# Another order of the projection steps, the last batch finished by token tile, and twenty transposes on TensorE ahead of the first products

## The edit

Twenty transposes of the identity are put ahead of the modulation products on TensorE; the identity goes first on SyncE's queue and the first x tiles go to ScalarE's. In the projection steps, statistics, shifts, the first query's split, the gates and the rounding of the rope weights move to other steps, and GpSimd does `rms` ahead of its other work. For the last batch the second feed-forward product runs token tile by token tile; the gate, the router weight, the bias and the residual are combined beforehand, and VectorE finishes and SyncE stores each tile by itself.

```diff
@@ sync
-            load_x(0)
+            sp.dma_start(ident[:, :], ident_in).then_inc(ld_ident, 16)
...
+            for t in range(NT):
+                sp.wait_ge(f_done, B + t)
+                sp.dma_start(out_rows[:, (B - 1) * NT + t, :], f_out[:, 1, t * D:t * D + D]).then_inc(stored[1], 16)
@@ tensor
+            pe.wait_ge(ld_ident, 16)
+            for n in range(20):
+                nc.tensor.transpose(bank[1][:, 0:P], ident[:, :], ident[:, :])
             pe.wait_ge(silu_done, 1)
             pe.wait_ge(ld_mod, 16)
...
+            def down_last():
+
+                b = B - 1
+                pe.wait_ge(f_summed, b)
+                for t in range(NT):
+                    for f in range(NF):
+                        if t == 0:
+                            pe.wait_ge(f_lo, (NF // 2) * b + f // 2 + 1)
+                        a = slice(f * S + t * P, f * S + t * P + P)
+                        done = three(bank[4 + t][:, 0:D], (act_hi[:, a], act_lo[:, a]),
+                                     (w2_hi[:, f * D:f * D + D], w2_lo[:, f * D:f * D + D]), f == 0, f == NF - 1)
+                    done.then_inc(f_half, 1)
@@ vector
+            v.memset(q_lo1[KW1:P, :].bitcast(F32), 0.0)
...
-            v.memset(q_lo1[KW1:P, :].bitcast(F32), 0.0)
             statistics(0)
-            statistics(1)
             shift(0)
             normed(0)
             dve.wait_ge(s_modt, 1)
...
+            statistics(1)
             shift(1)
             normed(1)
             statistics(2)
             shift(2)
             normed(2)
-            statistics(3)
-            shift(3)
             for b in range(B):
-                if b in (5, 9):
+                if b in (1, 5, 9):
                     shift(3 + b // 4)
...
-                if b == 2:
-                    gate_sizes()
-                if b in (3, 4):
-                    statistics(4, b - 3, 2)
-                if b in (7, 8):
-                    statistics(5, b - 7, 2)
-                    split_q(0, b - 7)
+                if b == 0:
+                    statistics(3)
+                if b in (2, 3):
+                    statistics(4, b - 2, 2)
+                if b in (6, 7):
+                    statistics(5, b - 6, 2)
+                if b in (8, 9):
+                    split_q(0, b - 8)
                 if 10 <= b < 14:
                     pe_low(b - 10)
                 rows(b)
-                if b == 2:
+                if b == 11:
+                    gate_sizes()
+                if b == 12:
                     gates()
...
+            def finish_last():
+
+                dve.wait_ge(f_tanh, B)
+                v.tensor_scalar(rout_w[:, 1, :], rout_t[:, 1, :], 1.0, 0.5, ALU.add, ALU.mult).then_inc(f_summed, 1)
+                dve.wait_ge(f_summed, B)
+                dve.wait_ge(ld_modg[1], 16 * (B // 2))
+                for t in range(NT):
+                    last = v.tensor_scalar(f_wg[:, t * D:t * D + D], mod_g[:, 1, :], rout_w[:, 1, t:t + 1], None, ALU.mult)
+                last.then_inc(f_weight, 1)
...
+                v.tensor_tensor(f_rest[:, :], f_bw[:, :], f_sum[:, :], ALU.add).then_inc(f_bias, 1)
...
+                for t in range(NT):
+                    col = slice(t * D, t * D + D)
+                    dve.wait_ge(f_half, t + 1)
+                    v.tensor_tensor(f_mix[:, col], bank[4 + t][:, 0:D], f_wg[:, col], ALU.mult).then_inc(f_scaled_last, 1)
+                    dve.wait_ge(f_scaled_last, t + 1)
+                    v.tensor_tensor(f_out[:, 1, col], f_mix[:, col], f_rest[:, col], ALU.add).then_inc(f_done, 1)
@@ scalar
+            n0, n1 = GROUPS[0]
+            act.dma_start(x_sb[:, n0 * D:n1 * D].rearrange("p (n d) -> p n d", d=D),
+                          x.rearrange("b (t p) d -> p (b t) d", p=P)[:, n0:n1, :]).then_inc(ld_x[0], 16)
...
-                if 10 <= b < 14:
-                    pe_high(b - 10)
+                if 9 <= b < 13:
+                    pe_high(b - 9)
@@ gpsimd
-            for i in range(4):
+            for i in range(3):
                 token_rstd(i)
             rms(0)
             for b in range(B):
+                if b + 1 < B:
+                    rms(b + 1)
                 if b in (1, 2):
                     for n in range(2):
                         scale_kv(2 * (b - 1) + n)
-                if b + 1 < B:
-                    rms(b + 1)
+                if b == 0:
+                    token_rstd(3)
...
-            finish(B - 1, 1, B // 2 - 1)
+            pool.wait_ge(ld_modg[1], 16 * (B // 2))
+            pool.wait_ge(f_summed, B - 1)
+            for t in range(NT):
+                last = g.tensor_tensor(f_gate[:, t * D:t * D + D], h2[:, 1, t * D:t * D + D], mod_g[:, 1, :], ALU.mult)
+            last.then_inc(f_gated, 1)
+            pool.wait_ge(f_gated, B)
+            pool.wait_ge(f_mixed, B - 1)
+            g.tensor_tensor(f_sum[:, :], f_gate[:, :], x_sb[:, (B - 1) * NT * D:B * NT * D], ALU.add).then_inc(f_own, 1)
```

More of the change, by code:

```diff
@@ L202, in adaln_layer @@
         f_out = sb("f_out", [P, 2, NT * D])
+        f_wg = sb("f_wg", [P, NT * D])
+        f_bw = sb("f_bw", [P, NT * D])
+        f_rest = sb("f_rest", [P, NT * D])
         ld_ident = sem("ld_ident")
@@ L299, in adaln_layer @@
         f_mixed = sem("f_mixed")
+        f_half = sem("f_half")
+        f_own = sem("f_own")
+        f_weight = sem("f_weight")
+        f_bias = sem("f_bias")
+        f_scaled_last = sem("f_scaled_last")
         f_gated = sem("f_gated")
@@ L343, in _ @@
         def _(sp):
-            sp.dma_start(ident[:, :], ident_in).then_inc(ld_ident, 16)
             x_rows = x.rearrange("b (t p) d -> p (b t) d", p=P)
@@ L421, in _ @@
             next_h(B - 3, 1)
-            for b in range(B - 4, B):
+            for b in range(B - 4, B - 1):
                 if b < B - 2:
@@ L425, in _ @@
                 store(b, b % 2)
-            for slot in range(2):
-                sp.wait_ge(stored[slot], 16 * (B // 2))
+            for t in range(NT):
+                sp.wait_ge(f_done, B + t)
+                sp.dma_start(out_rows[:, (B - 1) * NT + t, :], f_out[:, 1, t * D:t * D + D]).then_inc(stored[1], 16)
+            sp.wait_ge(stored[0], 16 * (B // 2))
+            sp.wait_ge(stored[1], 16 * (B // 2 - 1 + NT))
         @block.tensor
@@ L713, in _, with down @@
             leave(pe, "tensor")
-            def down(b, slot, first=False, last=False):
+            def down(b, slot, first=False):
                 if not first:
@@ L728, in down @@
                                          (w2_hi[:, f * D:f * D + D], w2_lo[:, f * D:f * D + D]), f == 0, f == NF - 1)
-                    if g == 1 and not last:
+                    if g == 1:
                         turn_h(b + 1, 1 - slot)
@@ L744, in _ @@
             up(B - 1)
-            down(B - 1, 1, last=True)
+            down_last()
         @block.vector
@@ L1131, in mix @@
                 last.then_inc(f_mixed, 1)
+            def finish_last():
[6 more added lines that the diff above has]
+                last.then_inc(f_weight, 1)
+                dve.wait_ge(f_weight, 1)
+                wide = b2_row[:, :].rearrange("p (a d) -> p a d", a=1).broadcast_to([P, NT, D])
+                v.tensor_tensor(f_bw[:, :].rearrange("p (t d) -> p t d", t=NT), f_wg[:, :].rearrange("p (t d) -> p t d", t=NT), wide,
+                                ALU.mult).then_inc(f_bias, 1)
+                dve.wait_ge(f_bias, 1)
+                dve.wait_ge(f_own, 1)
+                v.tensor_tensor(f_rest[:, :], f_bw[:, :], f_sum[:, :], ALU.add).then_inc(f_bias, 1)
+                dve.wait_ge(f_bias, 2)
+                dve.wait_ge(stored[1], 16 * (B // 2 - 1))
+                for t in range(NT):
[4 more added lines that the diff above has]
+                    v.tensor_tensor(f_out[:, 1, col], f_mix[:, col], f_rest[:, col], ALU.add).then_inc(f_done, 1)
             def products(b):
@@ L1170, in _ @@
             feed(B - 1, 1, last=True)
-            mix(B - 1, 1)
+            finish_last()
         @block.scalar
@@ L1562, in _ @@
                 finish_keys(b)
-                if b in (4, 8):
-                    token_rstd(3 + b // 4)
+                if b in (3, 7):
+                    token_rstd(3 + (b + 1) // 4)
             attention(0, first=True)
```

## The program it belongs to

```python
mod = (silu(c) @ wmod).reshape(16, 6, 1, -1)
sa, ca, ga, sb, cb, gb = (mod[:, i] for i in range(6))
ga = (2 * (ga >= 0) - 1) * maximum(abs(ga), 0.25)      # gb likewise
h = layernorm(x) * (1 + ca) + sa
x = x + ga * attention(h)        # latent attention: 16 heads, wq_a/wq_b and wkv_a/wkv_b, rmsnorm, rope, causal
h = layernorm(x) * (1 + cb) + sb
x = x + gb * ffn(h)              # router: top_k with K = 256 of the 256 tokens, so every token
# ffn(h) = h + sigmoid(h @ router_w + router_b) * (gelu(h @ w1 + b1) @ w2 + b2)
```

## Baseline

| what | value |
| --- | --- |
| time, median of 3 runs | 914.45 us (913.12 to 915.25) |
| the profiled execution: its time, and the span of its trace | 911.62 us, 910.1 us |
| busy in the span: PE, PEld, DVE, ACT, POOL | 864.9, 786.2, 629.9, 621.9, 678.5 us |
| PE busy in 20 to 30, 30 to 40, 40 to 50, 80 to 90, 90 to 100, 100 to 110 us | 8.84, 9.22, 7.36, 6.39, 7.05, 6.21 us |
| granted TensorE clock in 80 to 90, 90 to 100, 100 to 110 us | 0.83, 0.69, 0.79 of full speed |
| starts of the product groups L475 late in the stage | 66.80, 73.68, 80.75, 88.42, 94.74, 103.41 us |
| first attention product (L578) | 112.50 us |
| VectorE's gate operations (L875 to L887) | 32.45 to 33.43 and 34.71 to 36.57 us |

### One profiled run, no edit

One profiled execution on the slowest core, in us unless ns is written; L12 is line 12 of the kernel. 1 busy time (PEld: TensorE's weight loads), 2 busy tenths in 40 slices (PEclk: granted clock), 3 DMA queues, 4 the chain that ended last, 5 costly groups with the idle time before them and its releaser, 6 DMA issues.

```text
span 910.1 us, 23968 instructions
## 1 busy us (share of the span) xinstructions
PE 864.9 (95%) x6856; PEld 786.2 (86%) x6856; DVE 629.9 (69%) x2708; ACT 621.9 (68%) x2108; POOL 678.5 (75%) x881
## 2 busy tenths in 40 slices
PE   5886699999999999999999999999998999999996
PEld 4664479999899989998999999998997999999996
DVE  5875466767667667676676766766777687777873
ACT  3574377878777777777777877777866555566563
POOL 2653488888888898888888888889888276667662
PEclk9999799999999999999999999999999999999999
DMA  9700100000000000000000000000003021112111
GB/s 314 240 1 1 40 1 2 8 0 6 6 0 6 0 6 6 0 6 6 0 6 0 6 6 0 6 0 6 6 1 111 14 58 58 55 53 53 47 43 39
DMA packets 20143, 27.63 MB, mean 30 GB/s; under 512 B 2224, under 2 KB 16304, under 8 KB 19600
## 3 DMA queue, kind: packets, MB, share of 16 engines
q1 hardware_dynamic: 19296, 27.08, 9.4%
q0 software_dynamic: 32, 0.03, 0.1%
q10 hardware_dynamic: 784, 0.15, 0.1%
HBM read 22.99 MB, written 4.26 MB: 30 GB/s over the span
## 4 chain that ended last, share of the span: by engine, by line
PE 85%; DVE 7%; POOL 3%; issue 3%; ACT 1%; DMA 1%; SPq 0%; DVEq 0%; POOLq 0%; ACTq 0%
PE bank L578 18%; PE bank L606 10%; PE bank L437 10%; PE bank L438 9%; PE bank L439 9%; PE bank L589 9%; PE bank L557 3%; PE bank L563 3%; PE bank L558 3%; PE bank L564 3%; PE bank L559 3%; PE bank L475 2%; DVE bn_raw L778 1%; POOL probs L1498 1%; DMA x_sb<-in_L_attn_hidden_states 1%
## 5 line engine op out<-in xcount | busy, mean ns | idle before, releaser
L1498 POOL TENSOR_TENSOR probs<-probs,row_inv 128x256 f32<-128x256 f32 (+1 forms) x256 | 210.0, 842 | 30.4 <-DVE row_inv L937 22.2
L1280 ACT ACTIVATE probs<-scored,row_min 128x128 f32<-128x128 f32 (+1 forms) x512 | 226.1, 445 | 1.2
L1290 ACT ACTIVATE pt<-bank 128x384 f32<-128x384 f32 x128 | 63.1, 493 | 117.7 <-PE bank L589 117.7
L909 DVE CUSTOM_DVE_ANT_0 scored<-bank,mask_pad 128x128 f32<-128x128 f32 x256 | 73.3, 286 | 99.4 <-issue 88.9
L1486 POOL TENSOR_TENSOR query<-pe_rot,pe_cos 64x256 f32<-64x256 f32 x128 | 92.8, 725 | 32.0 <-ACT query L1270 26.7
L578 PE MATMUL bank<-key_t,query 128*128 (+2 forms) x512 | 108.6, 335 | 1.6 <-POOL query L1488 1.5
L911 DVE CUSTOM_DVE_ANT_0 scored<-bank,mask_pad 128x256 f32<-128x256 f32 x256 | 107.4, 420 | 0.0
L589 PE MATMUL bank<-ident,probs 128*128 128x128 f32 x768 | 105.7, 274 | 1.6 <-DVE pt L930 1.0
L589 PEld LDWEIGHTS bank<-ident,probs 128*128 128x128 f32 x768 | 90.2, 141 | 17.8 <-POOL probs L1498 5.8
L578 PE MATMUL bank<-key_sw,query 128*128 (+2 forms) x512 | 104.7, 327 | 0.0
L1483 POOL TENSOR_TENSOR pe_rot<-pe_rot,rope 128x256 f32<-128x256 f32 x128 | 94.2, 736 | 9.9 <-DVE pe_rot L922 7.4
(11 more groups left out here) (155 smaller groups left out, 2689.9 us busy)
## 6 DMA issues: line engine op xcount, KB each, us to landing
mod_h<-mod_rows SPq DMA_DIRECT2D x16, 256.0 KB, 3.5
out_x<-f_out SPq DMA_DIRECT2D x16, 256.0 KB, 2.1
x_sb<-in_L_attn_hidden_states SPq DMA_DIRECT2D x3, 1024.0 KB, 15.5
mod_g<-mod_rows SPq DMA_DIRECT2D x16, 128.0 KB, 2.9
gate_a<-mod_rows SPq DMA_DIRECT2D x16, 128.0 KB, 2.9
qn_t<-in_L_ffn_w SPq DMA_DIRECT2D x2, 1024.0 KB, 6.8
wqn_nat<-in_wqn_rows SPq DMA_DIRECT2D x1, 1536.0 KB, 14.2
wmod_late<-in_L_wmod SPq DMA_DIRECT2D x1, 1024.0 KB, 11.6
```

Of the source, the lines that this page charges most:

```text
L1280: last = a(probs[:, p % 2, j, c], scored[:, p % 2, j, c], ACT.Exp, scale=-1.0, bias=row_min[:, p % 2, n:n + 1], accum_out=row_sum[:, p % 2 ...
L1498: last = g.tensor_tensor(part, part, inv[:, :, t:t + 1].broadcast_to([P, 2, n]), ALU.mult)
```

## Forecast, written ahead of the run

TensorE was taken to bound most of the kernel, with gains only in the projection steps before 112 us and behind the last product: 914.45 - 11 - 2 - 3.5 is about 898 us, range 892 to 905.

## Measured

New time over old: 0.9694, so faster.

The changed kernel takes 886.38 us (median of 4 runs, 886.1 to 887.2) against 914.81 us before (4 runs): a ratio of 0.9694, 95% interval 0.9677 to 0.9711, so 28.4 us less. The profiled execution spans 884.5 us; its granted clock is at nine tenths of full speed or more in all 40 slices. From the first attention product (112.50 us before, 89.55 us after) to the end, 797.6 us became 794.95 us: of the 25.6 us between the two traces, 22.95 lie in the projection stage and 2.65 at the end. (The profiled execution of the kernel before took 911.62 us, less than any of its four timed ones, so the traces differ by less than the medians.)

What follows compares the result with a forecast made beforehand.

Steps and rivals of the forecast that it cites:

- Early steps: Projection steps before the late ones: TensorE already busy 9.22 of 10 us at 30 to 40 us, little gain; minus 2 us.
- Late steps: Last projection steps, 73.7 to 108.5 us: earlier rounding frees the rows, products follow at about 4 to 5 us; minus 11.
- Wait and clock: Last projection steps: TensorE, idle 2.95 us per step, falls to low speed; clock should be kept; counted within minus 11.
- The transposes: Kernel start: twenty transposes cost nothing while wmod_nat loads; first eight products may take 2.39 instead of 3.89 us.
- The end: Behind the last product: two VectorE operations (about 0.9 us) remain of 4.7 us, tile-ordered product held up some 0.4; minus 3.5.
- The rival that was priced at 916 us: Late steps: VectorE with gates stays the limit, clock falls; transposes delay first products 2 us; 916 us, slower 0.02.

## Afterwards

### Why the prediction was right in kind and too small

The main cause of the 28.4 us is that ScalarE rounds the rope weights one projection step earlier. Put into the kernel before by itself, this move took 914.22 to 895.4 us; taken out of the changed kernel, it cost 16.0 us (902.36 against 886.38). The second cause is that the token statistics and their power on GpSimd come a step earlier: taken back, the kernel took 891.81 us, 5.4 us more. The new end of the last batch is worth 2.4 to 2.75 us (2.4 by the traces; 889.13 us without it), and the twenty transposes nothing (886.35 us without them). Taken out one at a time, these make at most 16.0 + 5.4 + 2.75, about 24 us; the other moves (power of the rows first on GpSimd, gates later, first x tiles on another queue) were not tried by themselves, so how the remaining 4 us fall to them, or to effects of the moves on one another, stays open.

- **Direction and place: right.** The forecast was 898 us (892 to 905), faster, with the largest term in the last projection steps. The time came out below the range. The forecast's terms make 16.5 us; the traces show 7.4 in the early steps, 15.7 in the late ones and 2.65 at the end, less 0.2 lost between the first queries and the first attention product: 25.6.
- **Early steps: "gain little", minus 2, was the step that failed, and the largest miss.** The product of step 11 came 7.4 us earlier (73.52 to 66.09), 5.4 more than the forecast had. TensorE's 9.22 of 10 us busy, from 30 to 40 us, was taken for the whole stretch; from 40 to 50 us it was 7.36, in a row of the same table. Two idle times of TensorE of 2.27 us, up to 50.3 and up to 71.5 us, carry the label "issue" and were passed over. They were a chain: GpSimd's power of the token variances (1.65 us) came only when VectorE wanted it, VectorE stood 2.55 us, and TensorE's folding waited for what VectorE does next. The changed order formed the power a step earlier: the two idle times are gone, and with these moves taken back the kernel took 5.4 us more. Of the moved statistics the forecast said only that "later token statistics wait longer". The remaining 2.4 us were won by the product of step 6 (45.65 to 43.30), ahead of both idle times; which move brought them was not tried.
- **Late steps: the mechanism right, the term too small by 4.7 us.** The forecast took 11 us off the stretch from the product of step 11 to the first queries, with products "at about 4 to 5 us" from one to the next. That stretch went from 35.1 us (73.52 to 108.66) to 19.4 us (66.09 to 85.53): 15.7 us. The mechanism was the one named: before, product, squares, rounding, low part, rows and next product followed each other, and VectorE waited 3.3 to 6.3 us for the rounding in every one of these steps. What was wrong is the length of a freed step: the freed steps took 3.1 to 4.3 us, and the gates moved there (about 1.1 us of VectorE in step 11, 2 us in step 12) made two of them only about 1 us longer each than they are with the rounding moved alone (4.11 and 4.32 against 3.14 and 3.11).
- **Wait and clock.** The forecast counted the fall of TensorE's speed with the chain. With twenty transposes per step keeping TensorE at work in the old order, its granted clock stayed at 1.00 (2.4 GHz) where it had been 0.69, between the two levels, and eight products took 2.39 us instead of up to 4.61; yet the kernel won only 3.7 us, and the steps stayed 6.3 us long. The fillers themselves delayed two steps, by up to 2.2 us, so the clock's share is put at 3.7 to 5.9 us, an estimate that adds the 2.2 us back: the smaller part of the loss, and the chain of waits the larger. That the clock follows how busy TensorE has been is also what the Trainium skill says on its page "TensorE: Matmul & The Clock Gate" (section "What's actually happening"); the filled kernel, 1.00 against 0.69 in the same 10 us, agrees.
- **The transposes: right that they cost nothing, not that they might speed up the first products.** With them the first eight products took 3.42 to 4.43 us in four traces, without them 3.26 in one, and 3.89 in the kernel before.
- **The end: minus 3.5, measured 2.4 to 2.75.** The tail behind the last product shrank by 4.2 us (7.5 to 3.3), but the tile-ordered product stood 1.42 us, not 0.4, before its last terms: the last low part on VectorE took 1.73 us where it takes 0.69 with the old end. GpSimd's residual sum, moved ahead by the same edit, ran at that time (875.54 to 876.81 us).

The rival that was priced at 916 us (VectorE with the gates still the limit, clock still low) did not come about: the granted clock is at nine tenths or more in every slice after the change.

### What to carry to other kernels

Where engines work through lists in order, look for an operation whose result another engine wants in the same step, though its inputs have long been there, and issue it one step earlier: two such moves, of no arithmetic at all, gave most of 28 us here. Idle time that a profile labels "issue" may be, as it was here, a wait for an engine that waits itself; follow the list of the engine that frees the bank or the buffer. And price a chain by opening it: keeping TensorE's clock up with filler products recovered 3.7 us here, and taking the wait away 18.8.

### What the runs showed of the hardware

Three things were not expected. A subtraction of two SBUF tiles on VectorE (128x512) took 1.73 us when it began at 875.63 us, just behind the start of GpSimd's residual sum (875.54 us, 1.27 us long), and 0.69 us in the kernel with the old end, where GpSimd had nothing to do at that time. GpSimd's pair of 128x256 products took 2.21 us beside VectorE's subtractions, where the old end's pair took 1.41. The Trainium skill's page "GPSIMD Engine Reference" (section "1. Specifications") says that GpSimd's SBUF interfaces are shared with VectorE, with contention when a VectorE instruction has two SBUF inputs; these rows agree. But the subtraction ahead of it, at 874.18 us, kept to 0.69 us although it ran beside the second of GpSimd's products: that product began at 874.28 us and took 1.18 us, where one of the old end's pair took about 0.7. So in these rows the operation that begins second is the one that takes longer; this was not tested by itself.

And the work put ahead on TensorE left its first projection products slow. After 4.5 us of transposes, 3.5 us of modulation products with hardly a gap and an idle time of 2.79 us, eight products took 4.25 us at 15.20 us, while the granted clock of that stretch reads 1.00 (2.4 GHz); the next group, at 19.71 us, took 2.32 us, as it did before the change at 19.81 us. So in this trace the record of the clock does not show the slowness, and the durations do. Three other executions of kernels with the same beginning differ: around an idle time of 1.4 to 1.7 us ahead of the first transposes of x the granted clock fell, it reads 0.50 (1.2 GHz) from 14 to 16 us, and the eight products took 3.42, 4.43 and 3.52 us. Why work ahead of that idle time brought nothing was not tested.

Last, the kernel with the waits varies more from one execution to the next. Over 17 executions of the kernel before the time went from 911.09 us at a mean granted clock of 0.992 to 919.2 us at 0.982; the four of the changed kernel, at 0.993 to 1.0, lie within 1.1 us.
